# A two-layer graph attention kernel: one scaling per head pair, context additions on GpSimd, eight split key tiles instead of twelve, and two products from float32 operands

## The diff under test

`SPLIT_TILES` goes from twelve to eight of the sixteen key tiles, the even ones, so every pair of key tiles has one of each kind. `scale` is one multiplication per step; the additions into `ctxs`, 14 per block instead of 6, are GpSimd's. The transposed context, Wo, the transposed x1 and W1 are kept in float32, and the out-projection and `gat_h` use one float32 matmul where three 16-bit ones stood, so the remainders that VectorE made for them are gone. The multiplication by gamma and the layer norms' shifts go from VectorE to GpSimd for all but the last block's halves. The diff, cut to its core (the semaphores that are renamed with it are left out):

```diff
-    SPLIT_TILES = (0, 2, 3, 4, 6, 7, 8, 10, 11, 12, 13, 14)
+    SPLIT_TILES = (0, 2, 4, 6, 8, 10, 12, 14)
...
-        xTh = sb("xTh", [P, FT, N], F16)
-        xTl = sb("xTl", [P, FT, N], F16)
+        xT_parts = sb("xT_parts", [P, 2, FT, N], F16)
+        xTh, xTl = xT_parts[:, 0, :, :], xT_parts[:, 1, :, :]
+        x1f = xT_parts[:, :, :, :].rearrange("p a f n -> p (a f n)").bitcast(F32).rearrange("p (f n) -> p f n", f=FT)
         ctxs = sb("ctxs", [P, NT, F], F32)
-        cTh = sb("cTh", [P, FT, BLK], F16)
-        cTl = sb("cTl", [P, FT, BLK], F16)
+        cTf = sb("cTf", [P, FT, BLK], F32)
-        WTh = sb("WTh", [P, 4, FT, F], F16)
-        WTl = sb("WTl", [P, 4, FT, F], F16)
-        W1h = sb("W1h", [P, FT, F + 2], F16)
-        W1l = sb("W1l", [P, FT, F + 2], F16)
+        WTh = sb("WTh", [P, 3, FT, F], F16)
+        WTl = sb("WTl", [P, 3, FT, F], F16)
+        WOf = sb("WOf", [P, FT, F], F32)
+        W1f = sb("W1f", [P, FT, F + 2], F32)
...
-            return p // CH * (CH // 2 - 1) + max(p % CH - 2, 0) // 2
+            return p - -(-p // CH)
...
                 pool.wait_ge(ln_mean[kind], g + 1)
-                pool.tensor_scalar(rs[:, 0, :], mv[:, :, 1], EPS, None, ALU.add).then_inc(ln_eps[kind], 1)
+                pool.tensor_scalar(rs[:, 0, :], mv[:, :, 1], EPS, None, ALU.add)
+                pool.tensor_scalar(nmean[:, :], mv[:, :, 0], -1.0, None, ALU.mult).then_inc(ln_eps[kind], 1)
                 pool.wait_ge(ln_eps[kind], g + 1)
                 pool.tensor_tensor(rs[:, 1, :], rs[:, 0, :], mhalf[:, :], ALU.pow).then_inc(ln_rstd[kind], 1)
+                pool.wait_ge(ln_rstd[kind], g + 1)
+                pool.tensor_tensor(nmr[:, :], nmean[:, :], rs[:, 1, :], ALU.mult).then_inc(ln_shift[kind], 1)
...
-                if p % CH > 1 and p % 2 == 1:
+                if p % CH > 0:
                     pool.wait_ge(o_scaled, p + 1)
                     pool.wait_ge(summed, adds(p) + AHEAD)
-                    pool.tensor_tensor(dst, dst, osb[:, p // 2 % OSB, :, :], ALU.add).then_inc(summed, 1)
+                    pool.tensor_tensor(dst, dst, osb[:, p % OSB, :, :], ALU.add).then_inc(summed, 1)
...
-                pool.wait_ge(y_mult, g + 1)
+                pool.wait_ge(ln_done[0], g * 2 + h + 1)
+                pool.tensor_tensor(r1[:, half(h), :], r1[:, half(h), :], bcast(2), ALU.mult).then_inc(y_mult, 1)
+                pool.wait_ge(y_mult, g * 2 + h + 1)
                 pool.wait_ge(res_made, g * 2 + h + 1)
                 pool.tensor_tensor(r1[:, half(h), :], r1[:, half(h), :], x1t[:, half(h), :], ALU.add).then_inc(y_made, 1)
-            pool_first = {9: lambda g: rstd(0, g), 12: lambda g: [y_residual(g, h) for h in range(2)],
+            pool_first = {9: lambda g: rstd(0, g), 12: lambda g: y_residual(g, 0), 13: lambda g: y_residual(g, 1),
                           15: lambda g: rstd(1, g)}
...
-            def w1_value():
-                act.activation(W1h[:, :, :], w1f, ACT.Copy, scale=WS).then_inc(w1_hi, 1)
...
-                act.activation(cTh[:, o, :], D, ACT.Copy).then_inc(cT_hi, 1)
+                act.activation(cTf[:, o, :], D, ACT.Copy).then_inc(cT_made, 1)
...
-                act.activation(xTh[:, :, half_blk(n, h)], x1T_tile(n, h), ACT.Copy).then_inc(x1T_hi, 1)
+                act.activation(x1f[:, :, half_blk(n, h)], x1T_tile(n, h), ACT.Copy).then_inc(x1T_made, 1)
...
-            def w1_rest():
-                dve.wait_ge(w1_hi, 1)
-                dve.scalar_tensor_tensor(W1l[:, :, :], w1f, WS, W1h[:, :, :], ALU.mult, ALU.subtract).then_inc(w1_split, 1)
...
-                if p == 2:
+                if p == 1:
                     dve.wait_ge(v_split, NB + AHEAD)
-                into_ctx = p % CH < 2
-                dst = ctxs[:, :, g * P:(g + 1) * P] if into_ctx else osb[:, p // 2 % OSB, :, :]
+                into_ctx = p % CH == 0
+                dst = ctxs[:, :, g * P:(g + 1) * P] if into_ctx else osb[:, p % OSB, :, :]
                 dst = dst.rearrange("p t (b d) -> p b t d", b=2)
                 o = pair_banks(p)[:, :, 0:NT * DV].rearrange("p b (t d) -> p b t d", t=NT)[:, :, :, 0:DH]
                 by_sums = rz[:, p % 2, :, :].unsqueeze(3).to_broadcast([P, 2, NT, DH])
-                if p % 2 == 0:
-                    if not into_ctx:
-                        dve.wait_ge(summed, adds(p - 2) + AHEAD)
-                    elif n > 0:
-                        dve.wait_ge(cT_psum, n * 2 - 1 + g + AHEAD)
-                    dve.tensor_tensor(dst, o, by_sums, ALU.mult).then_inc(o_scaled, 1)
-                else:
-                    dve.tensor_tensor(o, o, by_sums, ALU.mult).then_inc(o_inplace, 1)
-                    dve.wait_ge(o_inplace, p // 2 + 1)
-                    dve.wait_ge(o_scaled, p)
-                    dve.tensor_tensor(dst, o, dst, ALU.add).then_inc(o_scaled, 1)
+                if not into_ctx:
+                    dve.wait_ge(summed, adds(p - 1) + AHEAD)
+                elif n > 0:
+                    dve.wait_ge(cT_psum, n * 2 - 1 + g + AHEAD)
+                dve.tensor_tensor(dst, o, by_sums, ALU.mult).then_inc(o_scaled, 1)
...
-            def shifts(kind, g):
-                dve.wait_ge(ln_rstd[kind], g + 1)
-                for t in range(NT):
-                    last = dve.tensor_scalar(nmr[:, t:t + 1], mv[:, t, 0:1], rs[:, 1, t:t + 1], -1.0, ALU.mult, ALU.mult)
-                last.then_inc(ln_shift[kind], 1)
-            def mix_rest(g, o):
-                dve.wait_ge(cT_hi, g * 2 + o + 1)
-                dve.tensor_tensor(cTl[:, o, :], D, cTh[:, o, :], ALU.subtract).then_inc(cT_split, 1)
...
-            def y_gamma(g):
-                dve.wait_ge(ln_done[0], (g + 1) * 2)
-                dve.tensor_tensor(r1[:, :, :], r1[:, :, :], rows[:, 2, :].unsqueeze(1).to_broadcast([P, NT, F]),
-                                  ALU.mult).then_inc(y_mult, 1)
...
-            dve_mix_pre = {6: lambda g: mix_add(g, 0), 7: lambda g: mix_add(g, 1), 10: lambda g: shifts(0, g),
-                           13: lambda g: mix_stats2(g, 2), 14: lambda g: mean(1, g)}
-            dve_mix_mid = {4: lambda g: mix_rest(g, 1), 8: lambda g: mix_stats1(g, 2, 3)}
+            dve_mix_pre = {6: lambda g: mix_add(g, 0), 7: lambda g: mix_add(g, 1),
+                           14: lambda g: mix_stats2(g, 2), 15: lambda g: mean(1, g)}
+            dve_mix_mid = {8: lambda g: mix_stats1(g, 2, 3)}
             dve_mix_post = {6: lambda g: mix_stats1(g, 0), 7: lambda g: mix_stats1(g, 1), 8: lambda g: mean(0, g),
-                            11: lambda g: y_gamma(g), 12: lambda g: mix_stats2(g, 0, 1), 13: lambda g: mix_stats2(g, 3)}
-            def x1T_rest(n, h):
-                dve.wait_ge(x1T_hi, 2 * n + h + 1)
-                dve.tensor_tensor(xTl[:, :, half_blk(n, h)], x1T_tile(n, h), xTh[:, :, half_blk(n, h)],
-                                  ALU.subtract).then_inc(x1T_split, 1)
...
-                split_mm(Dn[:, t % 2, :] if n < NB - 1 else Cn[:, t, :], [
-                    (cTh[:, o, t * P:(t + 1) * P], cTl[:, o, t * P:(t + 1) * P], WTh[:, 3, o, :], WTl[:, 3, o, :])
-                    for o in range(FT)], [(ones16[:, :], bo_rows[:, :])]).then_inc(mix_psum, 1)
+                dst = Dn[:, t % 2, :] if n < NB - 1 else Cn[:, t, :]
+                pe.matmul(dst, lhsT=ones16[:, :], rhs=bo_rows[:, :], start=True, stop=False)
+                for o in range(FT):
+                    last = pe.matmul(dst, lhsT=cTf[:, o, t * P:(t + 1) * P], rhs=WOf[:, o, :], start=False, stop=o == FT - 1)
+                last.then_inc(mix_psum, 1)
...
-                    split_mm(Sf[:, t, 0:F + 2], [
-                        (xTh[:, ft, cols], xTl[:, ft, cols], W1h[:, ft, :], W1l[:, ft, :]) for ft in range(FT)]
-                    ).then_inc(h_psum, 1)
+                    for ft in range(FT):
+                        last = pe.matmul(Sf[:, t, 0:F + 2], lhsT=x1f[:, ft, cols], rhs=W1f[:, ft, :], start=ft == 0, stop=ft == FT - 1)
+                    last.then_inc(h_psum, 1)
```

More of the change, by code:

```diff
@@ L128, in adj_resnorm_kernel @@
         abq = sb("abq", [P, 2, NT], F32)
+        nmean = sb("nmean", [P, NT], F32)
         nmr = sb("nmr", [P, NT], F32)
@@ L161, in adj_resnorm_kernel @@
         wnat = wst[:, 0:4 * FT * F].rearrange("p (w t f) -> p w t f", w=4, t=FT)
-        w1f = x1t[:, :, :].rearrange("p a f -> p (a f)")[:, 0:FT * (F + 2)].rearrange("p (t f) -> p t f", t=FT)
-        abc = cTl[:, :, :].rearrange("p a f -> p (a f)").bitcast(F32).rearrange("p (a f) -> p a f", a=2)
+        abc = cTf[:, 1, :].rearrange("p (a f) -> p a f", a=2)
         wtmp = xin[:, :, :].rearrange("p a c -> p (a c)").rearrange("p (a t f) -> p a t f", a=2, t=FT)
@@ L180, in adj_resnorm_kernel @@
         wT_psum, wT_hi, wT_split = sem("wT_psum"), sem("wT_hi"), sem("wT_split")
-        wa_made, w1_hi, w1_split, bias_made = sem("wa_made"), sem("w1_hi"), sem("w1_split"), sem("bias_made")
+        wa_made, bias_made = sem("wa_made"), sem("bias_made")
```

(99 more changed lines are left out.)

## What the kernel has to compute

```python
# layer 0
q, k, v = x @ Wq.T + bq, x @ Wk.T + bk, x @ Wv.T + bv      # 4 heads of 64
scores = clip(q @ k.T / sqrt(64), -10, 10)
scores = where(adj == 0, -10, scores)
ctx = softmax(scores) @ v
y = layernorm(ctx @ Wo.T + bo + x) * gamma + beta
x1 = layernorm(x + y)
# layer 1
h = x1 @ W1
s1, s2 = h @ a1[:256], h @ a1[256:]
e = leaky_relu(s1[:, None] + s2[None, :], 0.2) + (1 - adj) * -1e9
out = layernorm(x1 + softmax(e) @ h)
```

## The kernel as it stood

| | |
|---|---|
| time, three runs | 489.07 us median (488.34 to 511.91) |
| profiled execution, span of its slowest core | 484.9 us (cores 482.7 to 484.9) |
| layer 0's steps, about 46 to 330 us: granted TensorE clock | 1.00 |
| busy of the 250 us from 75 to 325 us | TensorE 237.1, VectorE 231.5, GpSimd 223.5, ScalarE 171.0 |
| the same, 325 to 370 us (45 us) | TensorE 38.1, VectorE 39.3, GpSimd 29.6, ScalarE 21.9; clock 0.83 from 350 us on |
| the same, 370 to 485 us (115 us) | TensorE 102.4, VectorE 83.4, GpSimd 62.3, ScalarE 84.6 |

### Profiler output for the unedited kernel

How to read it: one execution, slowest core, us unless ns; L and a number is a source line. 1 busy time by engine, 2 the same in 40 slices (tenths; PEclk the granted TensorE clock), 3 DMA queues, 4 the chain that set the end, 5 groups by cost and what they waited for, 6 DMA issues and landing times.

```text
span 484.9 us, 12429 instructions; the slowest of 8 cores (482.7 to 484.9 us)
## 1 busy us (share of the span) xinstructions
PE 442.9 (91%) x5261; PEld 318.8 (66%) x5261; DVE 400.5 (83%) x711; ACT 317.7 (66%) x406; POOL 351.3 (72%) x302
## 2 busy tenths in 40 slices
PE   5998999999999989999999999889689999989994
PEld 2564766777776766777666767578346777666783
DVE  2556799999989898989899999988989899795744
ACT  2345867868548858658677647455347877968872
POOL 1252969888898899998899798898836456454573
PEclk9999999999999999999999999999979999999998
DMA  6999500750001024103111010001100000100102
GB/s 164 185 130 129 90 1 7 127 81 10 3 2 45 3 45 79 34 2 67 24 23 46 1 47 1 1 1 45 45 1 0 2 1 2 43 1 1 45 1 88
DMA packets 17255, 19.67 MB, mean 41 GB/s; under 512 B 1328, under 2 KB 15664, under 8 KB 17200
## 3 DMA queue, kind: packets, MB, share of 16 engines
q0 software_dynamic: 7488, 8.39, 12.7%
q1 hardware_dynamic: 9168, 9.97, 7.6%
q10 hardware_dynamic: 544, 0.52, 0.4%
HBM read 23.07 MB, written 2.10 MB: 52 GB/s over the span
## 4 chain that ended last, share of the span: by engine, by line
PE 46%; DVE 28%; ACT 10%; POOL 8%; issue 6%; DMA 1%; POOLq 0%; SPq 0%; DVEq 0%; ACTq 0%
PE R L1382 9%; PE S L1351 9%; DVE probs L881 9%; POOL prest L482 5%; PE S L1303 5%; PE R L1303 4%; DVE R L1065 3%; PE S L1505 3%; PE S L1506 3%; PE S L1507 3%; PE R L1378 3%; ACT probs L648 3%; DVE st L917 3%; DVE probs L1164 2%; PE R L1379 2%
## 5 line engine op out<-in xcount | busy, mean ns | idle before, releaser
L482 POOL TENSOR_TENSOR prest<-probs 128x1024 f16<-128x1024 f32 x96 | 182.6, 1916 | 39.1 <-ACT probs L648 38.8
L648 ACT ACTIVATE probs<-probs,lift 128x1024 f32<-128x1024 f32 x128 | 145.5, 1149 | 80.6 <-DVE probs L881 80.3
L881 DVE SCALAR_TENSOR_TENSOR probs<-S,limit 128x1024 f32<-128x1024 f32 x128 | 151.3, 1215 | 2.1 <-PE S L1351 1.8
L1351 PE MATMUL S<-Q,K 64*128 64x512 f16 x768 | 96.4, 378 | 10.0 <-DVE probs L881 8.8
L1378 PE MATMUL R<-V,probs 128*128 128x65 f16 x768 | 100.8, 194 | 4.1 <-DVE osb L908 1.6
L1378 PEld LDWEIGHTS R<-V,probs 128*128 128x128 bf16 x768 | 83.6, 113 | 29.9 <-issue 18.2
L1379 PE MATMUL R<-V,probs 128*128 128x64 f16 x768 | 100.7, 195 | 0.0
L1380 PE MATMUL R<-V,prest 128*128 128x65 f16 x768 | 99.5, 192 | 0.0
L1382 PE MATMUL R<-V,probs 128*128 128x65 f32 x512 | 89.7, 288 | 0.0
L1382 PEld LDWEIGHTS R<-V,probs 128*128 128x128 f32 x512 | 76.8, 190 | 0.0
L1380 PEld LDWEIGHTS R<-V,prest 128*128 128x128 f16 x768 | 72.4, 99 | 0.0
(11 more groups left out here) (181 smaller groups left out, 779.4 us busy)
## 6 DMA issues: line engine op xcount, KB each, us to landing
limit<-adj POOLq DMA_DIRECT2D x12, 512.0 KB, 11.9
xin<-x SPq DMA_DIRECT2D x4, 512.0 KB, 4.4
Q<-x1t SPq DMA_DIRECT2D x4, 512.0 KB, 2.9
out<-x1t SPq DMA_DIRECT2D x3, 512.0 KB, 2.9
probs<-x SPq DMA_DIRECT2D x2, 512.0 KB, 11.6
Q<-adj POOLq DMA_DIRECT2D x4, 256.0 KB, 4.9
xin<-x SPq DMA_DIRECT2D x2, 256.0 KB, 5.7
x1t<-x SPq DMA_DIRECT2D x1, 512.0 KB, 10.4
```

The lines of the kernel that those rows point to most:

```text
L482: pool.tensor_tensor(prest[:, t % SLOTS, :, :], probs[:, t % SLOTS, :, :], pbf[:, t % SLOTS, :, :], ALU.subtract).then_inc(pool_rest_made, 1)
L648: act.activation(probs[:, t % SLOTS, :, :], probs[:, t % SLOTS, :, :], ACT.Exp, scale=1.0 / SC, bias=lift[:, 0:1]).then_inc(exped, 1)
L881: dve.scalar_tensor_tensor(probs[:, t % SLOTS, :, :], S[:, t % 2, :, :], -CLIP, limit[:, tile(t), blk(n)].unsqueeze(1).to_broadcast([P, 2, ...
L1351: last = pe.matmul(S[:, t % 2, e, :], lhsT=K[rows_e, kk, o, m * P:(m + 1) * P], rhs=Q[rows_e, n, qk * FT + o, :], start=(kk, qk) == passes ...
```

## Expected

The prediction took TensorE to bound layer 0's steps and summed 489 + 41 + 3 - 9 - 3 - 1 = 520 us, range 508 to 530, with slower by over 2% at 0.93.

## Timing with the edit

Run time went up by 5.3%.

The changed kernel takes 514.64 us (median of 4 runs, 514.38 to 515.11) against 488.72 us before: a ratio of 1.0529, 95% interval 1.0507 to 1.0551. It is slower by 25.9 us.

The account below looks back on a forecast made before the run.

Parts of the forecast that it names:

- TensorE bounds layer 0's steps, and the chain of waits mostly runs through its score matmuls: Layer 0's steps, 75 to 325 us: TensorE, busy 237.1 of 250 us, sets the time, the waits mostly through score matmuls.
- 32 steps at 1.27 us are +41 us: Layer 0: 32 of 64 steps newly get mixed pairs of key tiles, each step about 1.27 us longer, +41 us on TensorE.
- The rival that took the busy sums at their word: Layer 0: float32 tiles save 0.04 us per group, TensorE loses 10 us, time about 468 us; faster by over 2%: 0.04.
- The float32 out-projection costs 1 us more per block, +3: Out-projection: 2 16-bit and 4 float32 matmuls replace 14 in 1.53 us; 1 us more per block allowed, +3.
- Relief of VectorE and GpSimd returns 9 of the 13 us of TensorE's idle time: Layer 0's steps: work removed from VectorE and GpSimd can return only TensorE's idle time, counted as 9 of 13 us.
- Between the last attention step and layer 1's steps VectorE leads, and 3 us come back: Between 325 and 370 us: VectorE, busy 39.3 of 45 us, leads and loses some 4; 3 us counted as gain.
- 1 us at the start: Start of the kernel: a gain of 1 us was counted.
- Layer 1's steps stay: Layer 1's steps: no change in time was counted.

## Looking back

### Why the prediction was right, and where its terms were off

The kernel became slower by 25.9 us (514.64 against 488.72 us) because the change puts four more of sixteen key tiles through float32 matmuls, on TensorE, which bounds the attention steps of layer 0. That line alone in the kernel before gave 512.02 us, +23.2 us, with TensorE busy in all of the 250 us from 75 to 325 us.

- *TensorE bounds layer 0's steps, and the chain of waits mostly runs through its score matmuls.* Half right. In the kernel before, from 75 to 325 us, the score matmuls hold 15.3% of the chain and all of TensorE's work about half; the rest is VectorE, GpSimd and ScalarE. The forecast stood on TensorE's 237.1 busy us of 250, and that was enough, since the added work was larger than all of its idle time. After the change the whole of that stretch of the chain is TensorE's.
- *A float32 tile costs 0.25 us per group of 128 queries and a split one 0.09, whatever the busy sums say; 32 steps at 1.27 us are +41 us.* Right. The steps with two split tiles took 2.96 us before, and all plain steps take 4.24 after. The busy sums mislead because records overlap: a float32 tile has 0.35 us in both profiles, while the same three 16-bit matmuls have 0.39 before and 0.58 after (99.6 + 100.1 + 98.1 us for 512 of each), though one starts about every 0.03 us in both. The spacing of starts tells the price. The rival that took the busy sums at their word (489 less 10 less 13, which is 466 and not the 468 that was put down) is 49 us away. With the float32 tiles put together in pairs, the kernel took 504.5 us, and each such tile 0.226 us against 0.093 for a split one: so of the 0.16 us by which a tile got dearer 0.13 are the tile's own, and about 0.02 come from alternating float32 with 16-bit matmuls in one group.
- Where the price comes from: a record of such a tile takes 0.113 us when they stand back to back, though only 65 columns stream through it; halving the columns of the float32 tiles alone took 0.026 us off a group and left the rest. The Trainium skill, on the page "TensorE: Matmul & The Clock Gate", section "LDWEIGHTS (loading the stationary operand)", gives the number of weight columns over 1.2 as the ns of a load, by which an estimate for 128 columns is 107 ns; the 113 ns measured per record, load and matmul together, are near it. The same page, under "Weight-path perf modes — Fast Weight Load (FWL) and DoubleRow", says that the fast load is on for 128 weights of any type but FP32; the trace is in line with that: a 16-bit matmul of 64 or 65 columns comes every 31 ns, loads included. No run here changed the loads alone, so that they set the price is argued.
- *The float32 out-projection costs 1 us more per block, +3.* Right: two tiles of it take 1.96 us instead of 1.53 on the chain, 0.86 us per block (in 1.96 the 16-bit matmul that adds the bias is counted). Three of the four out-projections lie in layer 0's steps, and TensorE is busy there, counted from the very first score, for 307.6 us with the whole change and 305.0 with the tiles alone, 2.6 us apart, as three times 0.86.
- *Relief of VectorE and GpSimd returns 9 of the 13 us of TensorE's idle time.* Too small: TensorE's idle time in layer 0's steps went from 13.7 us to none. But the moved work deserves little credit for it: with the tiles alone it was gone too (250 of 250 us busy). A TensorE that needs 76 us per block instead of 66 hides everything beside it.
- *Between the last attention step and layer 1's steps VectorE leads, and 3 us come back.* This is the step that failed: nothing came back. The stretch took 42.9 us before and 43.1 after on the slowest cores; on core 1 of both, at a granted clock of 1.00, 38.1 and 38.5 us from the last `pv` to layer 1's first product. VectorE did lose about 3 us of work there, but I priced the h products, which moved to float32 too, at nothing, and TensorE gained 3.4 us. A tile of them takes 0.87 to 0.93 us in four float32 records, 0.67 as six 16-bit ones; over 16 tiles some 3 to 4 us, and the chain of waits there changed from VectorE's running maxima to these products (12 records in 2.67 us, 12 in 2.62, 20 in 4.37). The tiles have no part in it: with them alone the same 38.1 us stood, and with everything but them 38.5. The float32 products were never run alone, so their share is read from the records and the chain.
- *1 us at the start.* Not there. On the slowest cores the steps began 1.0 us later, but this lies within the spread of the eight cores, whose first score comes at 43.0 to 45.1 us before and at 42.9 to 45.9 after.
- *Layer 1's steps stay.* Nearly: 0.5 us longer.

The misses partly cancel: 4.7 us more idle time returned than counted, and outside the steps 1.6 us lost (1.0 and 0.6) where 4 were to be gained. The rest of the gap between 520 and 514.6 is in the +41 and +3, which would be 43.6 with the out-projection as measured: TensorE's busy time rose by 39.6. With the tiles alone it rose by 37.0 (268.0 to 305.0, counted from the very first score) where 41 were forecast, so the excess is in that term. A likely reason, not tested, is that a matmul's record of 0.19 us outlasts its slot of 0.03, so that every wait of TensorE before had some of its length counted as work.

Could the rest of the change have paid with the twelve tiles kept? Not as a whole: that kernel took 512.24 us. With 14 additions per block instead of 6, the multiplication by gamma and 24 remainders, GpSimd is busy for 76 us of every 79, and it, not TensorE, sets the steps; TensorE idles in between, and its granted clock fell to 0.69 on the mean of 7 us behind such waits. The eight split tiles instead of twelve make the room on GpSimd that this work needs, and TensorE pays for it. So the parts do not add: +23 for the tiles, +23 for the rest, +26 together. Whether one part of the rest, such as the single multiplication per step, would have paid alone was not run.

### What to carry to other kernels

Price a matmul by the spacing of starts in a saturated stretch, never by its group's busy sum or mean: for narrow float32 matmuls with a fresh 128-column weight each, the spacing was 2.4 times that of three 16-bit matmuls that do the same. Work moved off an engine that is not the bound pays nothing here, and it needs room where it goes (GpSimd was busy for 89% of these steps); room made by giving work to the bounding engine is paid for in full, less that engine's idle time. Where float32 tiles are needed, put them next to one another: the pairs of one kind saved 10 us over mixed ones.

### What was not expected of the hardware

Alternation of float32 and 16-bit matmuls costs about 0.02 us per group when the float32 one has 65 columns. With 33 columns the group takes 0.315 us, 0.026 less, and no run tells how much of that is the alternation. A float32 matmul with 256 columns took 0.43 us (four records in 0.87 for two), less than twice the 0.226 of one with 65: at 65 columns something other than columns sets its time. And moving the bound to another engine can cost TensorE its clock: with the twelve split tiles kept and GpSimd as the bound TensorE was at its lower level, 1.2 GHz, for part of each block (a float32 tile's records 0.48 us on the chain instead of 0.25), after waits of 1.1 and 1.6 us, while in the changed kernel with TensorE always busy the granted clock was 1.00 throughout layer 0's steps.
